# The gate's product of a state-space layer moved from GpSimd to VectorE, with a new order of six middle batches

## What was changed

`skip` writes its sum back to `PY` in PSUM instead of to `G`. `gate` is a VectorE instruction that multiplies `PY` by silu(z) into `G`, where it was a GpSimd instruction on `G` in place. `fold` of the next block now waits for `gate` instead of `skip`, and the wait for the previous batch's `tail` moves from `skip` to `gate`. The position table is replaced: batches 1 to 6 repeat one new set of positions at a stride of 635, with each kind of step and each index moved by an amount of its own; the first and last batches shift a little. Every kind of step is moved; the lines of `skip`, `gate` and `us_ld` are shown.

```diff
-    "skip": [[373, 523, 661, 810], [986, 1124, 1291, 1457], [1621, 1759, 1926, 2092], [2256, 2394, 2561, 2727],
...
-    "gate": [[337, 540, 743, 828], [1035, 1159, 1324, 1464], [1670, 1794, 1959, 2099], [2305, 2429, 2594, 2734],
...
-    "us_ld": [[124, 517, 622, 765], [965, 1090, 1211, 1431], [1600, 1725, 1846, 2066], [2235, 2360, 2481, 2701],
...
+    "skip": [[371, 521, 662, 809], [971, 1121, 1271, 1455], [1604, 1756, 1906, 2090], [2239, 2391, 2541, 2725],
...
+    "gate": [[372, 522, 663, 811], [989, 1137, 1296, 1465], [1624, 1772, 1931, 2100], [2259, 2407, 2566, 2735],
...
+    "us_ld": [[124, 515, 624, 763], [920, 1081, 1257, 1372], [1554, 1716, 1892, 2007], [2189, 2351, 2527, 2642],
...
@@ GpSimd
-                def gate(b, k):
-                    after(pool, "skip", b, k)
-                    done(pool.tensor_tensor(G[:, k], G[:, k], US[:, 1], ALU.mult), "gate")
-
...
-                    elif what == "gate":
-                        gate(b, i)
@@ TensorE, fold_states
                     if n % 4 == 0 and g:
-                        after(pe, "skip", *divmod(g // 4 - 1, NB))
+                        after(pe, "gate", *divmod(g // 4 - 1, NB))
@@ VectorE
                     after(dve, "fold", b, *range(4 * k, 4 * k + 4))
                     loaded(dve, b, "small_in")
                     dve.wait_ge(over["us_in"], 16 * (NB * b + k + 1))
+                    done(dve.scalar_tensor_tensor(out=PY[:], in0=US[:, 0], scalar=Dp[:, k:k + 1], in1=PY[:],
+                                                  op0=ALU.mult, op1=ALU.add), "skip")
+
+                def gate(b, k):
+                    after(dve, "skip", b, k)
                     if b == 0:
                         dve.wait_ge(over["gate_dma"], 16)
                     if k == 0:
                         after(dve, "tail", b - 1, *range(NT))
-                    done(dve.scalar_tensor_tensor(out=G[:, k], in0=US[:, 0], scalar=Dp[:, k:k + 1], in1=PY[:],
-                                                  op0=ALU.mult, op1=ALU.add), "skip")
+                    done(dve.tensor_tensor(G[:, k], PY[:], US[:, 1], ALU.mult), "gate")
```

More of the change, by code:

```diff
@@ L1526 @@
     "dbu": [[6, 25, 30, 37, 15, 39, 60, 41, 82, 74, 69, 81, 90, 95, 196, 102, 191, 176, 217, 224, 257, 228, 250,
[55 rows of a table removed]
-    "scan": [[238, 256, 259, 262, 268, 267, 279, 284, 306, 301, 334, 308, 343, 341, 362, 348, 370, 358, 389, 387,
[27 rows of a table removed]
-    "mult": [[246, None, 261, None, 275, None, 299, None, 316, None, 335, None, 356, None, 364, None, 377, None,
[52 rows of a table removed]
[55 rows of a table added]
+    "scan": [[238, 256, 259, 262, 268, 267, 279, 284, 306, 301, 334, 308, 342, 340, 360, 347, 370, 356, 391, 388,
[27 rows of a table added]
+    "mult": [[246, None, 261, None, 275, None, 299, None, 316, None, 335, None, 354, None, 362, None, 376, None,
[52 rows of a table added]
@@ L1663 @@
         4707, None, 4728, None, 4733, None, 4765, None, 4762, None, 4800, None, 4807, None, 4833, None, 4849, None,
         4856, None, 4884, None, 4894, None, 4916, None, 4938, None, 4951, None, 4952, None, 4980, None, 5004, None,
[1 row of a table removed]
-    "fold": [[288, 312, 345, 361, 400, 442, 489, 501, 542, 582, 614, 654, 699, 730, 773, 788], [836, 870, 919, 947,
[6 rows of a table removed]
-    "skip": [[373, 523, 661, 810], [986, 1124, 1291, 1457], [1621, 1759, 1926, 2092], [2256, 2394, 2561, 2727],
-        [2891, 3029, 3196, 3362], [3526, 3664, 3831, 3997], [4161, 4299, 4468, 4597], [4767, 4901, 5035, 5138]],
@@ L1675 @@
-    "gate": [[337, 540, 743, 828], [1035, 1159, 1324, 1464], [1670, 1794, 1959, 2099], [2305, 2429, 2594, 2734],
-        [2940, 3064, 3229, 3369], [3575, 3699, 3864, 4004], [4209, 4335, 4496, 4604], [4780, 4906, 5082, 5139]],
-    "us_ld": [[124, 517, 622, 765], [965, 1090, 1211, 1431], [1600, 1725, 1846, 2066], [2235, 2360, 2481, 2701],
-        [2870, 2995, 3116, 3336], [3505, 3630, 3751, 3971], [4138, 4265, 4387, 4588], [4715, 4859, 4964, 5096]],
-    "dd_ld": [[59, 68, 106, 78, 133, 108, 270, 209, 471, 447, 485, 509, 538, 592, 649, 612], [754, 752, 793, 759,
[6 rows of a table removed]
@@ L1686 @@
-    "bc_ld": [[46, 48, 113, 55], [658, 709, 831, 845], [1299, 1351, 1467, 1481], [1934, 1986, 2102, 2116], [2569,
-        2621, 2737, 2751], [3204, 3256, 3372, 3386], [3839, 3891, 4007, 4021], [4518, 4603, 4615, 4675]],
-    "h_load": [[], [355], [936], [1574], [2209], [2844], [3479], [4126]],
-    "xt": [[3, 4], [372, 376], [958, 964], [1593, 1599], [2228, 2234], [2863, 2869], [3498, 3504], [4148, 4129]],
-    "xta": [[11], [379], [973], [1608], [2243], [2878], [3513], [4152]],
-    "xtv": [[9], [384], [974], [1609], [2244], [2879], [3514], [4147]],
@@ L1692 @@
-    "ssq": [[0, 5, 7, 1], [399, 371, 396, 405], [989, 957, 978, 995], [1624, 1592, 1613, 1630], [2259, 2227, 2248,
-        2265], [2894, 2862, 2883, 2900], [3529, 3497, 3518, 3535], [4179, 4139, 4159, 4176]],
-    "fx": [[26], [430], [1018], [1653], [2288], [2923], [3558], [4182]],
-    "pow": [[2], [455], [1036], [1671], [2306], [2941], [3576], [4206]],
[4 rows of a table removed]
-    "cinit": [[23, 19, 51, 43], [422, 449, 465, 486], [1011, 1031, 1043, 1063], [1646, 1666, 1678, 1698], [2281,
-        2301, 2313, 2333], [2916, 2936, 2948, 2968], [3551, 3571, 3583, 3603], [4239, 4222, 4186, 4216]],
@@ L1702 @@
-    "conv": [[38, 58, 70, 33, 42, 79, 61, 76, 94, 50, 65, 80], [432, 440, 446, 458, 473, 491, 475, 493, 510, 503,
[9 rows of a table removed]
-    "silu": [[63, 87, 86, 84], [514], [1101], [1736], [2371], [3006], [3641], [4272]],
-    "us_st": [[44, 71], [533], [1127], [1762], [2397], [3032], [3667], [4297]],
-    "ssm": [[91], [529], [1123], [1758], [2393], [3028], [3663], [4300]],
-    "ssmc": [[107], [532], [1125], [1760], [2395], [3030], [3665], [4309]],
-    "ssm_st": [[24], [535], [1134], [1769], [2404], [3039], [3674], [4320]],
@@ L1717 @@
-    "dt_ld": [[29], [558], [1164], [1799], [2434], [3069], [3704], [4327]],
-    "abs": [[128, 143, 136, 160], [590, 577, 584, 600], [1189, 1173, 1188, 1209], [1824, 1808, 1823, 1844], [2459,
-        2443, 2458, 2479], [3094, 3078, 3093, 3114], [3729, 3713, 3728, 3749], [4377, 4352, 4398, 4386]],
-    "sexp": [[148, 181], [623], [1245], [1880], [2515], [3150], [3785], [4421]],
-    "relu": [[145, 135, 156, 141], [694, 692, 606, 615], [1341, 1340, 1221, 1230], [1976, 1975, 1856, 1865], [2611,
-        2610, 2491, 2500], [3246, 3245, 3126, 3135], [3881, 3880, 3761, 3770], [4519, 4517, 4354, 4392]],
@@ L1723 @@
-    "sln": [[150, 185], [646], [1269], [1904], [2539], [3174], [3809], [4446]],
-    "del": [[187, 236], [698, 674], [1344, 1319], [1979, 1954], [2614, 2589], [3249, 3224], [3884, 3859], [4526,
-        4461]],
-    "du": [[194, 239], [708, 680], [1347, 1322], [1982, 1957], [2617, 2592], [3252, 3227], [3887, 3862], [4530,
-        4506]],
-    "dd_st": [[49, 166], [749], [1388], [2023], [2658], [3293], [3928], [4557]],
-    "xrt": [[73, 92], [605, 671], [1214, 1315], [1849, 1950], [2484, 2585], [3119, 3220], [3754, 3855], [4405,
-        4493]],
@@ L1731 @@
-    "xrtc": [[88, 112], [618, 678], [1233, 1321], [1868, 1956], [2503, 2591], [3138, 3226], [3773, 3861], [4414,
-        4503]],
-    "k_ld": [[203], [664], [1304], [1939], [2574], [3209], [3844], [4374]],
-    "rank": [[321, 278, 302, 300], [687, 724, 712, 703], [1336, 1361, 1356, 1346], [1971, 1996, 1991, 1981], [2606,
-        2631, 2626, 2616], [3241, 3266, 3261, 3251], [3876, 3901, 3896, 3886], [4575, 4548, 4543, 4511]],
-    "ranks": [[323], [726], [1365], [2000], [2635], [3270], [3905], [4582]],
@@ L1737 @@
-    "sel": [[144, 142, 119, 129], [733, 757, 875, 747], [1372, 1402, 1512, 1381], [2007, 2037, 2147, 2016], [2642,
-        2672, 2782, 2651], [3277, 3307, 3417, 3286], [3912, 3942, 4052, 3921], [4599, 4713, 4600, 4650]],
-    "proj": [[101, 109, 140, 137, 103, 120, 121, 154, 206, 153, 189, 297, 298, 331, 324, 311, 360, 414, 366, 380,
[10 rows of a table removed]
-    "projc": [[126, 130, 152, 168, 158, 138, 163, 167, 227, 164, 192, 315, 327, 369, 325, 314, 374, 417, 378, 388,
[10 rows of a table removed]
-    "score": [[179, 183, 233, 272, 383, 450, 519, 550, 601, 650, 693, 695], [775, 835, 897, 990, 1104, 1150, 1215,
[5 rows of a table removed]
@@ L1767 @@
-    "max": [[210, 213, 231, 232, 248, 243, 264, 265, 395, 392, 448, 451, 524, 554, 583, 573, 627, 610, 642, 636,
[10 rows of a table removed]
-    "expl": [[175, 174, 173, 184, 172, 182, 177, 188, 198, 241, 216, 247, 222, 197, 225, 234, 266, 276, 271, 280,
[13 rows of a table removed]
-    "turn": [[195, 200, 252, 244, 287, 283, 336, 317, 427, 439, 484, 513, 553, 575, 621, 596, 669, 656, 677, 686,
[10 rows of a table removed]
-    "turnc": [[212, 201, 255, 253, 296, 292, 339, 330, 435, 445, 504, 530, 585, 598, 647, 626, 685, 660, 682, 690,
[10 rows of a table removed]
-    "value": [[254, 333, 352, 390, 589, 630, 631, 672, 717, 728, 767, 781], [925, 948, 1088, 1163, 1250, 1267, 1279,
[5 rows of a table removed]
@@ L1820 @@
```

(130 more changed lines are left out.)

## What the kernel has to compute

```python
def step(h, inp):
    d_t, b_t, c_t, u_t = inp
    dA = jnp.exp(d_t[..., None] * A)
    h = dA * h + d_t[..., None] * b_t[:, None, :] * u_t[..., None]
    y = jnp.einsum('bds,bs->bd', h, c_t)
    return (h, y)
_, ys = jax.lax.scan(step, h0, xs)
y = jnp.moveaxis(ys, 0, 1) + D_param * x_d      # "skip"
y = y * _silu(z)                                # "gate"
return jnp.einsum('btd,md->btm', y, W_out)      # part of "tail"
```

## The kernel as it stood

| what | value |
| --- | --- |
| median of 3 runs | 1920.42 us (1915.7 to 1920.87) |
| profiled execution, its own time | 1914.38 us |
| its span | 1912.6 us |
| TensorE matmuls, busy | 1695.3 us (89%) |
| VectorE busy | 1492.8 us (78%) |
| GpSimd busy | 1391.2 us (73%) |
| ScalarE busy | 1380.9 us (72%) |
| chain that ended last | PE 33%, POOL 10%, issue 6%, ACT 5%, DMA 5%, DVE 3% |

### One profiled run, no edit

The page is one execution under the profiler, slowest core; times in us unless marked ns, Lnnn a source line. Parts: engine busy times, 40 slices in busy tenths (PEclk is TensorE's granted clock), DMA queues, the critical chain, the costliest instruction groups (busy, mean ns, idle before and its releaser), DMA issues.

```text
span 1912.6 us, 44200 instructions
## 1 busy us (share of the span) xinstructions
PE 1695.3 (89%) x13508; PEld 1017.0 (53%) x13508; DVE 1492.8 (78%) x2774; ACT 1380.9 (72%) x3284; POOL 1391.2 (73%) x1147
## 2 busy tenths in 40 slices
PE   5889899899788478879989989999999999998897
PEld 3557566576466235346446545545545545545554
DVE  4755674675544698988889989989989989988896
ACT  3666676776654387777887887887887897796674
POOL 2533822833834318899899899899899899988996
PEclk8889899999898798999999999999999999999899
DMA  9334363364454664336426436435445446354430
GB/s 293 98 121 111 108 175 93 105 184 112 107 163 88 180 182 118 106 107 146 132 77 177 134 78 163 140 97 160 116 122 156 115 114 172 90 144 126 129 78 23
DMA packets 160088, 245.77 MB, mean 128 GB/s; under 512 B 30672, under 2 KB 105040, under 8 KB 159856
## 3 DMA queue, kind: packets, MB, share of 16 engines
q1 hardware_dynamic: 147568, 226.15, 41.9%
q0 software_dynamic: 12288, 16.79, 4.3%
HBM read 169.39 MB, written 73.47 MB: 127 GB/s over the span
## 4 chain that ended last, share of the span: by engine, by line
PE 33%; POOL 10%; issue 6%; ACT 5%; DMA 5%; DVE 3%; SPq 2%; POOLq 0%; DVEq 0%; ACTq 0%
PE bank L2301 30%; POOL HB L2246 6%; POOL HB L2252 3%; PE bank L2391 2%; SPq L2169 2%; ACT bank L2579 1%; DMA dd_scratch<-U 1%; DVE bank L2785 1%; DMA X<-x_scratch 1%; ACT PT L2509 1%; DMA BC<-ssm_scratch 1%; PE bank L2419 1%; DVE HB L2785 1%; ACT PR L2617 1%; DMA out<-X 1%
## 5 line engine op out<-in xcount | busy, mean ns | idle before, releaser
L2246 POOL TENSOR_TENSOR HB<-DD,BC 128x512 f32<-128x512 f32 x512 | 644.3, 1284 | 122.8 <-DMA DD<-dd_scratch 62.7
L2579 ACT ACTIVATE bank<-DD,A 128x512 f32<-128x512 f32 x512 | 351.9, 691 | 128.7 <-DVE HB L2790 73.7
L2785 DVE TENSOR_TENSOR_SCAN bank<-bank,HB 128x512 f32<-128x512 f32 x256 | 311.7, 1218 | 40.3 <-ACT bank L2579 25.4
L2252 POOL TENSOR_TENSOR HB<-HB,BC 128x512 f32<-128x512 f32 x256 | 324.7, 1282 | 20.0 <-DVE HB L2785 19.9
L2785 DVE TENSOR_TENSOR_SCAN HB<-bank,HB 128x512 f32<-128x512 f32 x256 | 310.4, 1213 | 18.9 <-POOL HB L2246 15.7
L692 POOL DMA_INDIRECT X<-expert_out_scratch,slot x64 | 115.1, 1798 | 139.1 <-DMA expert_out_scratch<-YS 109.3
L2790 DVE TENSOR_TENSOR HB<-bank,BC 128x512 f32<-128x512 f32 x256 | 175.4, 685 | 14.6 <-DVE bank L2785 0.5
L2301 PE MATMUL bank<-HB,fold 128*32 128x512 f32 x1024 | 139.9, 618 | 30.7 <-POOL HB L2252 16.7
L2391 PE MATMUL bank<-ident,PR 128*128 128x128 f32 x768 | 117.4, 285 | 21.0 <-ACT PR L2610 9.4
L2391 PEld LDWEIGHTS bank<-ident,PR 128*128 128x128 f32 x768 | 89.3, 144 | 86.6 <-issue 49.6
L2301 PE MATMUL bank<-Ka,Qa 64*128 64x128 f32 (+1 forms) x768 | 112.0, 411 | 20.4 <-ACT PT L2509 15.3
(11 more groups left out here) (288 smaller groups left out, 3757.6 us busy)
## 6 DMA issues: line engine op xcount, KB each, us to landing
DD<-dd_scratch SPq DMA_DIRECT2D x512, 128.0 KB, 3.6
ROW<-row_scratch SPq DMA_DIRECT2D x64, 256.0 KB
BC<-ssm_scratch SPq DMA_DIRECT2D x128, 128.0 KB, 4.9
US<-us_scratch SPq DMA_DIRECT2D x32, 512.0 KB, 5.0
XL<-sorted_scratch SPq DMA_DIRECT2D x92, 128.0 KB, 2.6
expert_out_scratch<-YS SPq DMA_DIRECT2D x92, 128.0 KB, 1.9
us_scratch<-U SPq DMA_DIRECT2D x8, 1024.0 KB, 4.2
us_scratch<-SD SPq DMA_DIRECT2D x7, 1024.0 KB, 6.7
```

The costliest lines, as they stand in the source:

```text
L2246: done(pool.tensor_tensor(HB[:, c % HR], du, bc, ALU.mult), "dbu")
L2252: done(pool.tensor_tensor(h, h, bc, ALU.mult), "cg")
L2579: done(act.activation(PD[n % 2][:], delta, ACT.Exp, scale=A[:, k:k + 1]), "dA")
L2785: done(dve.tensor_tensor_scan(h if n % 2 else dA, dA, h, 0.0, ALU.mult, ALU.add), "scan")
```

## Forecast, written ahead of the run

TensorE, 95.3% busy, was taken to bound the kernel, with about 7.0 us idle per batch. Savings of 2.3 us per batch, about 18 us in eight batches, took 1920 to 1902, say 1903 us; range 1886 to 1922 us.

## On the chip

Slower: a run takes 1.5% more time than it did.

The changed kernel takes 1946.58 us (median of 9 runs, 1941.47 to 1954.16) against 1917.18 us for the kernel before in 10 runs: a ratio of 1.015, 95% interval 1.0123 to 1.0178. It is slower by 1.5%, where 1903 us was forecast, and outside the range of 1886 to 1922.

A forecast was written before the change was run, and what follows sets the result against it.

The forecast's parts named there:

- the sum itself: Over eight batches: 1.8 us for the last gate product plus 0.5 us for GpSimd's relief, 2.3 us per batch, about 18 us.
- the sentence on what speaks against the gain: Longer-held accumulator and reordered middle batches might cost TensorE 2 us per batch net, giving about 1934 us; chance of slower 0.16.
- TensorE leads, with little idle time left in a batch: Middle batches: TensorE is 95.3% busy, leaving about 7.0 us idle per 148.65 us batch, the most any reshuffling can win.
- the two costs that the prediction named for a slower outcome: PSUM accumulator held longer, and reordered middle batches; together perhaps 2 us of TensorE's time per batch beyond what they give.
- the accumulator, held for one VectorE instruction more: In PSUM: the next channel block's fold waits for two steps on a VectorE that is 90% busy; not priced separately.
- The mechanism of the moved product: Four gate products per batch leave GpSimd (5.1 us less work) for VectorE (2.7 us more), saving 2.3 us per batch.
- the last product of a batch on the path: Gate product straight before TensorE's output projection: 0.6 us shorter, plus 1.2 us saved by not queueing behind GpSimd's other products.
- The 0.5 us put down for GpSimd's relief: Gain per batch from GpSimd's remaining relief, kept at 0.5 us since TensorE already fills most of the batch.
- The durations used: On VectorE, 687 ns for each moved gate product and 726 ns for the sum before it, now written to PSUM.

## Looking back

### Why the prediction was wrong

The measured outcome is 1946.58 us, 1.5% slower than before, and its main cause is the new position table. With the product moved to VectorE and the positions of before, the kernel took 1906.09 us; with the new positions as well, 1946.58 us. So the new positions cost 40.5 us. With the product left on GpSimd they cost 59.6 us (1976.03 against 1916.45 us). The clock does not explain it: with the moved product, the granted clock is 1.00 from 900 to 1700 us with either table.

- **The step that failed is the sum itself: it held no term for the new order.** It priced the moved product and took the rest of the change for free; the new order of the six middle batches stood only in the sentence on what speaks against the gain, at 2 us per batch and about 1934 us (2 us in each of eight batches on top of 1920 us would be 1936), with a chance of 0.16 for slower. Measured, it is 40.5 us; in the traces each of the third to the sixth batch took 146.97 us on average with the old positions and 154.13 us in the changed kernel. From 900 to 1700 us TensorE idles 55.4 us in the changed kernel and 26.8 us with the old positions.
- **That TensorE leads, with little idle time left in a batch, was right,** but it was used in one direction only. Idle time of 7 us per batch caps what a new order can win; it says nothing of what one can lose.
- **The order loses by TensorE's waits, more than half of them for banks to be emptied.** Sorted by releaser, TensorE's waits for a PSUM bank that ScalarE (or VectorE) had still to read rose from 2.4 to 6.5 us per batch, and those for its operands from 2.7 to 4.5 us; together that is 5.9 of the 7.2 us that a batch got longer. The plainest one: a projection that stands directly behind the transpose that filled its bank waits 0.84 us in each batch for the copy. These waits came with the positions: in a kernel with only the first half of each batch in the new positions the first half showed 1.2, 0.8 and 1.0 us of them, and none of the three with only the second half new. The sorting is read from traces, and no run took the bank waits alone away. What the table would need to be as good as the old one is left open.
- The Trainium skill, in "Perfetto Trace Analysis", section "Optimizing Tensor Performance", says that matmul groups should rotate through PSUM banks so that emptying one overlaps the next group's matmuls. The trace agrees: where the next group took the bank just being emptied, there was no overlap, and the wait was 0.84 us.
- **Putting back a part of the old order gave nothing back.** With SyncE's transfers back in their old places the kernel took 1.019 of before, with GpSimd's steps 1.0334, with VectorE's maxima 1.0485, none of them below the whole new table's 1.015. TensorE's and ScalarE's own orders were not put back alone, so whether one of them would do stays open. Less work for VectorE helped little: with half of the columns of VectorE's products with C left out in the first half of each middle batch, 8.9 us came back in the new order and 5.7 us in the old.
- **Of the two costs that the prediction named for a slower outcome, only the new order was there.** The other was that the accumulator, held for one VectorE instruction more, would hold up the next block's sum. Of the waits of TensorE's matmuls in the changed kernel, from 900 to 1700 us, none is released by the gate's product.
- **The mechanism of the moved product was right, its size too large.** 18 us were forecast, 2.3 us per batch; alone it gave 10.4 us (1916.45 to 1906.09 us, a ratio of 0.9944), 1.3 per batch. The mis-sized term is the last product of a batch on the path, taken as 1.8 us (0.6 us shorter and 1.2 us less queueing): TensorE's idle time ahead of its output projection, put down to the gate's product on GpSimd, was 3.1 us from 900 to 1700 us, and that is the row that sizes it, 0.6 us per batch of 148.65 us. With the product on VectorE it was gone (0.3 us was left, released by another copy); the two rows stand below this list. The 0.5 us put down for GpSimd's relief is about what the traces show: TensorE's sum over the states waited 6.7 us for GpSimd's products with C before and 3.4 us with the product moved, 0.6 us per batch. The durations used were right: 672 ns measured for 687, 739 ns for 726.
- The Trainium skill, in "GPSIMD Engine Reference", section 4.1, puts GpSimd at about half VectorE's speed for elementwise operations with two inputs. The trace agrees: the product took 1277 ns on GpSimd in the kernel before and 674 ns on VectorE, with one input in PSUM, in the changed one (medians).

TensorE's output projection from 900 to 1700 us (busy us, mean ns, idle before it and releaser), before and with the product moved in the positions of before:

```profile
L2301 PE MATMUL bank<-Wout,G 128*128 128x256 f32 x160 | 38.3, 382 | 3.1 <-POOL G L2256 3.1
```

```profile
L2022 PE MATMUL bank<-Wout,G 128*128 128x256 f32 x160 | 38.3, 382 | 0.3 <-ACT PT L2230 0.3
```

### What to carry to other kernels

A change of mechanism that comes with a new schedule is two changes: price both, and measure each without the other (here a gain of 0.6% and a loss of 2.1% under one name). Here, with one engine 95% busy and two others at 90% or more, a different order had little to win and more to lose; in such a kernel the chance of slower belongs near the chance of faster. Read that engine's waits by releaser: one released by a tile that the instruction doesn't read is a buffer taken over too early. And a part of a schedule is hard to judge by putting it into another: no mixture here was faster than either whole.

### What was unexpected

One VectorE instruction with two inputs in SBUF took as long as GpSimd let it. The comparison of ranks (L2766, 128x128) took between 338 and 2573 ns in the changed kernel, and in 29 of its 32 places it ends 146 to 154 ns after a GpSimd instruction does. In the kernel before, one of them took 5395 ns: it was held through the rest of one GpSimd product and through three more that began after it. From the timelines of VectorE and of GpSimd in the changed kernel:

```profile
1160.42 2.55 DVE L2766 SCALAR_TENSOR_TENSOR Sel<-KR,KC,before 128x128 f32<-128x128 f32 x1
1162.90 0.07 DVE L2766 DVE_READ_ACCUMULATOR Sel<-KR,KC,before 128x1 f32 x1
```

```profile
1160.47 2.35 POOL L2268 TENSOR_TENSOR SD<-XT,SD 128x1024 f32<-128x1024 f32 x1
1162.90 2.35 POOL L2275 TENSOR_TENSOR U<-SD,U 128x1024 f32<-128x1024 f32 x1
```

The gate's product on VectorE, with one input in PSUM, took 662 to 692 ns in all 32 places. The Trainium skill's "GPSIMD Engine Reference", section 1, names contention with VectorE instructions that have two SBUF inputs; the trace agrees, and it shows the price: 2573 ns in place of 338, next to a GpSimd instruction of 2.35 us.
